# Norm statistics spread over the tiles, separate banks for the last outputs, and a new order of first loads in a two-layer Perceiver-style network

### What is the reference?

```python
def layernorm(x): return (x - mean(x)) / sqrt(var(x) + 1e-5)

def cross(xn, kv):                    # H = 16 heads, kv 128 x 64 per batch
    q_big = einsum('bshk,hkq->bshq', (xn @ Wq.T), w_kc_q)        # layer 1: rotary on q_big
    q_r = einsum('bshq,hqr->bhsr', q_big, W_qr)
    k_r = einsum('bld,hdr->bhlr', rope(kv), W_kr)
    attn = softmax(einsum('bhsr,bhlr->bhsl', q_r, k_r))
    ctx = einsum('bhsl,bld->bhsd', attn, rope(kv))
    return einsum('bhsd,hkd->bshk', ctx, w_kc_kv) @ Wo.T

x = x + cross0(layernorm(x), ctx)                    # folded weights, one pair of heads at a time
x = x + self_attention_with_cam_bias(layernorm(x))
x = x + ternary_ffn(layernorm(x))                    # w -> round(w / mean|w|), x -> int8
x = x + cross1(layernorm(x), ctx)
x = x + rotary_self_attention(layernorm(x))
x = x + gated_ffn_fp8(layernorm(x))
```

### What does the change do?

In the first projection the first pair's weights are loaded ahead of x, and x has one semaphore for each half. The product a of a pair is issued one step earlier, the transposes of x are split in two parts, the key groups move to later steps, the loads of the self attention's weights move to the last pair, and the loop over pairs is unrolled. In both cross attentions the layer norm's groups are pairs of tiles; each tile's statistics are taken in the step after its output was added, and only tile 7's are left to the next block. The outputs of the last two tiles get PSUM banks 0 and 1; the last one does its products with the high halves before the low halves are there. Two sizes of ternary weights are taken after the tile loop and the third in the self attention, whose means come two steps later. In the ternary network's last steps the statistics go tile by tile too, and the five parts of the second layer's first folding change their order.

```diff
+    def count(dve, t):
+        nc.vector.bn_stats(m.all_stats[:, t, :], m.x[:, t, :]).then_inc(counted, 1)
+    def aggregate(dve, t):
+        dve.wait_ge(counted, t + 1)
+        nc.vector.bn_aggr(m.all_moments[:, t, :], m.all_stats[:, t, :]).then_inc(aggregated, 1)
+    def variance(dve, q):
+        dve.wait_ge(aggregated, groups[q][1])
...
 # first projection
-    with eng.Fori(1, PAIRS // 2 - 1) as i:
+    for n in range(PAIRS):
+        step(n, n % 2, n // 2, n + 1 < PAIRS)
...
-        KEY_GROUPS = {1: (0, 1), PAIRS - 2: (2, 3)}
+        KEY_GROUPS = {PAIRS - 4: (0, 1), PAIRS - 3: (2, 3)}
...
-            for q in range(2):
-                rows = slice(q * TH, (q + 1) * TH)
-                sp.dma_start(m.x[:, rows, :], x_in[:, rows, :]).then_inc(x_loaded, 16)
-            sp.dma_start(m.ident[:], a["ident"]).then_inc(ident_loaded, 16)
...
                     sp.dma_start(dst[u][:], a[name][n]).then_inc(loaded[u], 16)
-                if isinstance(n, int) and n == 1:
+                if n == 0:
+                    for q in range(2):
+                        rows = slice(q * TH, (q + 1) * TH)
+                        sp.dma_start(m.x[:, rows, :], x_in[:, rows, :]).then_inc(x_loaded[q], 16)
+                    sp.dma_start(m.ident[:], a["ident"]).then_inc(ident_loaded, 16)
+                if n == 2:
                     keys.sync(sp)
+                if n == PAIRS - 1:
                     prep.load(sp)
...
                 if more:
-                    multiply_a(n + 1, v, i + u)
+                    multiply_b(n + 1, v)
                 project(n, u, 0)
+                if isinstance(n, int) and n == 0:
+                    for k in (2, 3):
+                        ln.transpose(pe, k)
                 if more:
-                    multiply_b(n + 1, v)
+                    multiply_m(n + 1, v)
                     multiply_o(n + 1, v)
-                    multiply_m(n + 1, v)
+                if later(n):
+                    multiply_a(n + 2, u, i + 2)
                 project(n, u, 1)
...
 # cross attention
-        ln = normalise_steps(nc, g, f"{tag}_ln")
+        ln = normalise_steps(nc, g, f"{tag}_ln", groups=[(2 * q, 2 * q + 2) for q in range(TILES // 2)])
...
-        mix_bank, out_bank = g.bank[4][:], g.bank[5][:, 0:D]
+        mix_bank = g.bank[4][:]
+        out_bank = [g.bank[k][:, 0:D] for k in (5,) * (TILES - 2) + (0, 1)]
...
-                    wait(pe, added, t)
+                    if t < TILES - 2:
+                        wait(pe, added, t)
...
+            def last_output():
+                t = TILES - 1
+                pe.wait_ge(mix_high, B)
+                for n in range(PAIRS):
+                    hi = ctx_hi[t % 2][:, n, :, :].rearrange("p b s -> p (b s)")
+                    nc.tensor.matmul(out_bank[t], hi, m.out_hi[:, n, :], start=(n == 0), stop=False)
+                    nc.tensor.matmul(out_bank[t], hi, m.out_lo[:, n, :], start=False, stop=False)
+                pe.wait_ge(mix_kept, B)
+                for n in range(PAIRS):
+                    lo = ctx_lo[t % 2][:, n, :, :].rearrange("p b s -> p (b s)")
+                    mm = nc.tensor.matmul(out_bank[t], lo, m.out_hi[:, n, :], start=False, stop=(n == PAIRS - 1))
+                mm.then_inc(out_done, 1)
...
-                if weights and 3 <= i < 6:
-                    weights.size_of(act, i - 3)
...
+            tile_loop(act, step)
+            if weights:
+                for k in range(2):
+                    weights.size_of(act, k)
...
-                if i == TILES - 1:
-                    ln.statistics(dve, 0)
+            def norm(i, u):
+                if u == 1 and 3 <= i < TILES + 2:
+                    dve.wait_ge(added, i - 2)
+                    ln.count(dve, i - 3)
+                    if i == TILES + 1:
+                        ln.scale(dve, 2)
+                if u == 0 and 4 <= i < TILES + 3:
+                    ln.aggregate(dve, i - 4)
+                    if i in SCALED:
+                        ln.variance(dve, SCALED.index(i))
+                    if i == TILES + 1:
+                        ln.variance(dve, 2)
+                    if i - 1 in SCALED:
+                        ln.scale(dve, SCALED.index(i - 1))
...
 # self attention of layer 0; that of layer 1 alike
+            ln.count(dve, TILES - 1)
...
-                if i == 0:
-                    ln.statistics(dve, 1)
+                if i == 1:
+                    prep.means(dve)
...
-                    ln.scale(dve, 1)
+                    ln.scale(dve, 3)
...
 # ternary network
-                    ln.statistics(dve, 1)
+                    ln.scale(dve, 0)
+                    dve.wait_ge(added, TILES - 1)
+                    ln.count(dve, TILES - 2)
+                    ln.aggregate(dve, TILES - 2)
+                    ln.variance(dve, 1)
```

More of the change, by code:

```diff
@@ L476, in _ @@
             pe.wait_ge(ident_loaded, 16)
-            ln.tensor(pe)
-            pair_loop(pe, step)
+            for k in (0, 1):
+                ln.transpose(pe, k)
+            multiply_a(1, 1, 1)
+            pair_loop(step)
         @block.scalar
@@ L503, in step @@
                 if more:
-                    keep_a(n + 1)
+                    keep_b(n + 1)
                 lat.high(act, n, u, 0)
+                if isinstance(n, int) and n == 0:
+                    for k in (2, 3):
+                        ln.high(act, k)
                 if more:
-                    keep_b(n + 1)
+                    keep_m(n + 1, v)
                     keep_o(n + 1)
-                    keep_m(n + 1, v)
+                if later(n):
+                    keep_a(n + 2)
                 lat.high(act, n, u, 1)
@@ L517, in _ @@
             keep_m(0, 0)
-            ln.scalar(act)
-            pair_loop(act, step)
+            for k in (0, 1):
+                ln.high(act, k)
+            keep_a(1)
+            pair_loop(step)
         @block.vector
@@ L534, in step @@
                 lat.low(dve, n, u, 0)
+                if isinstance(n, int) and n == 0:
+                    for k in (2, 3):
+                        ln.low(dve, k)
                 if more:
@@ L540, in step @@
                     keys.vector(dve, KEY_GROUPS[n])
-            dve.wait_ge(x_loaded, 32)
-            ln.vector(dve)
+            for q in range(2):
+                dve.wait_ge(x_loaded[q], 16)
+                ln.statistics(dve, q)
+            ln.scale(dve, 0)
+            keep_o(0)
             keep_m(0, 0)
-            keep_o(0)
-            pair_loop(dve, step)
+            ln.scale(dve, 1)
+            for k in (0, 1):
+                ln.low(dve, k)
+            pair_loop(step)
 def cross_attention(nc, g, tag, weights=None):
@@ L631, in output @@
                     for k, (lhs, rhs) in enumerate(factors):
-                        mm = nc.tensor.matmul(out_bank, lhs, rhs, start=(n == 0 and k == 0),
+                        mm = nc.tensor.matmul(out_bank[t], lhs, rhs, start=(n == 0 and k == 0),
                                               stop=(n == PAIRS - 1 and k == len(factors) - 1))
@@ L676, in step @@
                         exponentials(j, u, 1)
-            def after(i):
-                if weights and 3 <= i < 6:
-                    weights.size_of(act, i - 3)
[L681 to L684, removed]
+                    if middle and not head:
+                        ln.high(act, u)
+            tile_loop(act, step)
+            if weights:
+                for k in range(2):
+                    weights.size_of(act, k)
         @block.gpsimd
@@ L703, in step @@
                             op=ALU.mult).then_inc(normed, 1)
+                    if u == 0 and i in SCALED:
+                        ln.rstd(pool, SCALED.index(i))
             if weights:
@@ L706, in _ @@
             tile_loop(pool, step)
+            ln.rstd(pool, 2)
         @block.vector
@@ L1130, in tensor @@
     def tensor(pe, k):
-        if k < 4:
-            e, c = k // CC, k % CC
+        wait(pe, kept, k)
+        if k in LARGE:
+            e, c = LARGE[k]
             pe.wait_ge(g.r1_loaded[e], 16 * 6)
-            wait(pe, kept, k)
             for h in range(2):
@@ L1139, in tensor @@
         else:
-            wait(pe, kept, 4)
+            pe.wait_ge(g.r1_loaded[1], 16 * 6)
             for w in range(2):
@@ L1400, in _ @@
                 if i == TILES:
-                    ln.statistics(dve, 0)
+                    ln.count(dve, 0)
                 if i == TILES + 1:
-                    ln.scale(dve, 0)
+                    dve.wait_ge(added, TILES - 2)
+                    for t in range(1, TH):
+                        ln.count(dve, t)
+                    for t in range(TH):
+                        ln.aggregate(dve, t)
+                    ln.variance(dve, 0)
+                    for t in (TH, TH + 1):
+                        ln.count(dve, t)
+                        ln.aggregate(dve, t)
 def load_rotary_pair(nc, g, eng, n, u):
@@ L1679, in low @@
```

(8 more changed lines are left out.)

98 lines of the change are left out of this document (53 added, 45 removed).

### Where does the old version spend its time?

How to read it: one execution, slowest core, us unless ns; L and a number is a source line. 1 busy time by engine, 2 the same in 40 slices (tenths; PEclk the granted TensorE clock), 3 DMA queues, 4 the chain that set the end, 5 groups by cost and what they waited for, 6 DMA issues and landing times. The chain is left out here.

```text
span 807.6 us, 16000 instructions
## 1 busy us (share of the span) xinstructions
PE 693.7 (86%) x5487; PEld 464.3 (57%) x5490; DVE 588.5 (73%) x1152; ACT 426.2 (53%) x1314; POOL 370.3 (46%) x313
## 2 busy tenths in 40 slices
PE   4998799889566669999995999779999999999786
PEld 3664566579324434344432677447777777777544
DVE  3366787766678746666575788798888898888577
ACT  1365789525257622222244788236555555559764
POOL 3500554347136404344485555256676676666200
PEclk9999899999869859999999999999999999999989
DMA  9445000000030030522010000012221233130001
GB/s 242 121 138 202 1 2 1 1 2 1 1 91 1 1 110 1 148 100 92 1 39 1 2 2 2 1 40 61 60 58 40 59 113 112 44 107 23 1 1 54
DMA packets 33572, 41.92 MB, mean 52 GB/s; under 512 B 15072, under 2 KB 23264, under 8 KB 32608
## 3 DMA queue, kind: packets, MB, share of 16 engines
q1 hardware_dynamic: 33504, 41.06, 17.1%
HBM read 40.00 MB, written 1.05 MB: 51 GB/s over the span
## 5 line engine op out<-in xcount | busy, mean ns | idle before, releaser
L2003 POOL TENSOR_TENSOR ra_direct<-ra_direct,ra_crossed 128x512 f32<-128x512 f32 x64 | 81.3, 1270 | 78.7 <-DVE ra_crossed L2179 78.5
L661 ACT ACTIVATE c_probs<-bank,c_neg_max 128x128 f32<-128x128 f32 x256 | 91.6, 388 | 26.3 <-DVE c_neg_max L740 26.3
L2179 DVE SCALAR_TENSOR_TENSOR ra_crossed<-bank,ra_bias,ra_sin 64x512 f32<-64x512 f32 x128 | 96.0, 750 | 1.9
L700 POOL TENSOR_TENSOR c_probs<-c_probs,c_inverse 128x512 f32<-128x512 f32 x64 | 66.7, 1043 | 63.1 <-DVE c_inverse L715 63.1
L1468 POOL TENSOR_TENSOR r_turned<-r_times_a,r_times_b 128x1024 f32<-128x1024 f32 x24 | 56.4, 2350 | 72.2 <-DVE r_times_b L1667 72.2
L661 ACT ACTIVATION_READ_ACCUMULATOR c_probs<-bank,c_neg_max 128x1 f32 x256 | 58.1, 227 | 0.0
L2131 ACT ACTIVATE ra_probs_t<-bank 64x256 f32<-64x256 f32 x64 | 24.2, 379 | 60.8 <-PE bank L2073 60.5
L1746 POOL TENSOR_TENSOR ra_w_lo<-ra_raw,ra_w_hi 128x768 f16<-128x768 f32 x32 | 52.7, 1647 | 0.0
L2137 ACT ACTIVATE ra_probs<-ra_masked,ra_neg_max 128x64 f32<-128x64 f32 x128 | 43.1, 338 | 17.2 <-DVE ra_neg_max L2199 17.1
L58 PE MATMUL bank<-xt_hi,ra_w_hi 128*128 128x512 f16 x128 | 49.3, 385 | 1.6 <-DVE ra_crossed L2179 0.9
L58 PE MATMUL bank<-xt_lo,ra_w_hi 128*128 128x512 f16 x128 | 48.9, 382 | 0.0
(11 more groups left out here) (271 smaller groups left out, 2092.5 us busy)
## 6 DMA issues: line engine op xcount, KB each, us to landing
ra_raw<-l_attn_w_dram SPq DMA_DIRECT2D x32, 384.0 KB, 3.1
wq<-l_wq_dram SPq DMA_DIRECT2D x16, 256.0 KB, 2.8
wo<-l_wo_dram SPq DMA_DIRECT2D x16, 256.0 KB, 3.2
wkcq<-l_wkcq_dram SPq DMA_DIRECT2D x16, 192.0 KB, 3.0
ra_wo<-l_attn_wo_dram SPq DMA_DIRECT2D x1, 2048.0 KB, 9.7
wqr<-l_wqr_dram SPq DMA_DIRECT2D x16, 96.0 KB, 3.1
x_res<-x_dram SPq DMA_DIRECT2D x2, 512.0 KB, 4.6
wkv<-l_wkv_dram SPq DMA_DIRECT2D x16, 64.0 KB, 2.9
```

Source lines behind the costliest of these rows:

```text
L661: e = nc.scalar.activation(probs[u][:, n, :], score_bank[u][q][:, n - q * HP, :], ACT.Exp, bias=neg_max[u][:, n:n + 1], accum_out=total[u] ...
L700: nc.gpsimd.tensor_tensor(out=probs[u][:, at, :], in0=probs[u][:, at, :], in1=inverse[u][:, at].unsqueeze(2).broadcast_to([P, HP, L]), op= ...
L2003: nc.gpsimd.tensor_tensor(out=direct[e][k][:], in0=direct[e][k][:], in1=crossed[k][:], op=ALU.add).then_inc(roped, 1)
L2179: ins = nc.vector.scalar_tensor_tensor(dst[out_lo:out_lo + rows].rearrange("p t (b s) -> p (t b) s", b=2), src[lo:lo + rows], bias[e][lo:l ...
```

### How fast was the old version?

| | |
|---|---|
| median of 3 runs | 806.4 us (803.45 to 808.24) |
| profiled execution: its time, its span | 809.39 us, 807.6 us |
| TensorE / VectorE / ScalarE / GpSimd busy | 693.7 / 588.5 / 426.2 / 370.3 us |
| mean granted TensorE clock | 0.954 |
| a weight tile wo (256 KB), issue to landing | 3.2 us |

### What happened to the run time?

New time over old: 0.9838, so faster.

The kernel after took 791.82 us (791.06 to 794.29, 4 runs) against 804.92 us (801.41 to 808.24, 4 runs) of the kernel before on the same chip: a ratio of 0.9838, with an interval of 0.9801 to 0.9875, or 13 us less. The profiled execution took 794.29 us, its span 792.1 us; against the span of before that is 15.5 us less, and these 15.5 are what the traces can be asked about.

A forecast was written before the change was run, and what follows sets the result against it. The prediction took hand-overs, no single engine, to bound the changing stretches. Start -3, cross ends -7, following starts -3, sizes -1 and longer tile steps +3 sum to -11: 795 us from 806.4, range 787 to 803.

The forecast's parts named there:

- the ternary network's end: End of the ternary network: the change there was claimed to be worth little, with no term in the sum.
- longer tile steps: Tile steps: each gets longer by 0.4 to 0.6 us of VectorE work; where it shows, +3 us in all.
- The two cross ends: Ends of both cross attentions: half of VectorE's 3.5 us (1.75) plus the bank's wait, -3.4 us an end, -7 for two.
- The output's own bank: End of each cross attention: TensorE's wait of 1.62 us for the one output bank before the last output goes.
- The two following blocks' starts: Starts of both self attentions: one tile's statistics stay instead of four, some -1.5 us each with aggregation, -3 for two.
- The sizes: Ternary weight sizes, one taking 1.95 us on ScalarE between exponentials: of three, about 1 us was paid there, -1.
- The start: First projection: weights ahead of x bring the first product some 3.5 us earlier, late x takes back half a microsecond: -3.
- The rival: Pair loop and tiles: about a microsecond's load wait per pair, moved VectorE work fully on the chain: 811 us; slower 0.04.

### Why the forecast held, and which terms did not

The forecast was 795 us, in a range of 787 to 803, from a sum of -11; measured were 791.82 against 804.92 us, -13. **The main cause of the gain is the forecast one: the statistics and the scaling of tiles left VectorE's chain at the end of the two cross attentions and at the start of the two blocks behind them.** In the traces the one step that held a block of statistics and scaling fell from 10.40 to 7.27 us at both ends. With that part alone the kernel took 799.82 us instead of 809.29 (ratio 0.9865, interval 0.9773 to 0.9957). The rest is about -5 us from the first projection (803.27 instead of 809.29 with it alone, ratio 0.9939, interval 0.9901 to 0.9978), -2.8 from the moved sizes as the trace has it, and about +4 given back at the ternary network's end; with 10.9 for the first part by its ratio these add to about -14.7, within what the intervals leave. The first part is the largest by the medians and in the traces (10.5 us, against 6.1 for the first projection), but the intervals of the two ratios overlap. That the whole came within 2 us of the forecast is partly luck: longer tile steps (forecast +3, measured nothing) and the ternary network's end (forecast as nothing, measured about +4) were both wrong, in opposite directions.

**The two cross ends, forecast -7.** Right in mechanism, a little small. The changed kernel's lead grows by 4.7 us from the fifth to the last tile of the first cross attention, and by 3.6 in the second; the difference of 1.1 lies in one step that took either 6.4 or 7.5 us in the kernels with the old end. Two thirds and more of it is one step, from the fifth to the sixth tile: 10.4 us before, 7.27 after, 3.1 less in both cross attentions. That is the step which held the statistics of four tiles (1.41) and their scaling (2.09), 3.50 us of VectorE. The forecast took half of these 3.5 as gain. Nearly all of it was: VectorE was busy for 9.73 of the step's 10.4 us, and TensorE waited 2.14 us for it. The output's own bank, forecast at 1.62 for each end, is less: TensorE's wait of 1.62 did vanish, but the last step got shorter by about 0.75 only (3.37 to 2.63). The two mis-sizings went in opposite directions and hid each other. The bank was not run by itself, and the split of the last output acts in the same step.

**Longer tile steps, forecast +3.** This failed. In the first cross attention with the sizes in place, a tile step was 9.41 us with and without a single 0.42 us statistics in it, and in the second one 8.46 and 8.47. TensorE is busy for the whole of such a step (8.46 us), and VectorE waits 0.30 us for it just where the 0.42 us statistics now stand; the next copy starts 1.58 us after the reduction in both kernels. VectorE's work of one tile fits there; a block of four does not. The step of the reasoning that failed is the one that charged moved work at a fixed share of its duration instead of asking which engine the step waits for, and whether the other one has an idle place in it.

**The two following blocks' starts, forecast -3.** Measured -2.0 (first self attention) and -0.5 (rotary self attention). The first is as forecast and a little more; in the second the single statistics of 0.43 that remains still stands behind the handover, and a third of the expected gain came.

**The sizes, forecast -1.** Mis-sized: each of the three lengthened its tile step by 0.94 us (9.41 against 8.47), -2.8 together. One took 1.95 us on ScalarE, so half of each was paid. They were not run by themselves; the trace has them at three separate steps, and with the other parts of the cross attention changed and the sizes left where they were, the 9.41 stayed.

**The start, forecast -3.** Measured were about -5, and the mechanism was wrong: the gain hangs on the new order of the products, to which the forecast gave no term, so that its size was near is luck. The step that failed: the first product starts some 3.5 us earlier, x comes later and takes half a microsecond of that back, and 3 reach the end. The product did start 3.1 earlier. But moving the weights ahead of x by itself made the kernel 11 us slower (820.3, ratio 1.0135, interval 1.0058 to 1.0212), since x then arrived when GpSimd rotated the keys, and VectorE's scaling of the eight tiles took 8.69 us instead of 2.84. With the keys' loads moved behind it, the same order of loads was worth nothing (ratio 1.0014, interval 0.9961 to 1.0066): the first folding began 1.7 us earlier, but x and with it the first projection product came 1.9 us later. The new order of the products alone brought 0.9975 (interval 0.994 to 1.0011), both together 0.9939; between the order alone and no change the times are not clear of noise. What the traces show is when TensorE goes from its lower to its higher rate (1.2 and 2.4 GHz by the spacing of its products): the same 512-column product takes 0.63 us until 37 to 53 us after the start in all four profiles with the old order of the products, and until 24 to 27 in all four with the new one. The late keys are not the reason: the kernel with weights first, late keys and the old order changes late. From there to the end of the projection it takes 0.38. Why the old order gets there later isn't settled: in both orders TensorE is busy nearly without a gap before the change, and the kernel before works from 23.3 to 37 us without a long wait.

**The ternary network's end, forecast as worth little.** It very likely costs: with the old end put back into the changed kernel it took 787.96 us against 791.82, measured apart. In the trace 2.0 us are lost between the fifth rounded tile and the last addition, and 0.5 at the handover: the small foldings got ahead of the seventh tile, and the last addition waits behind the scaling of four tiles on VectorE. A lower granted clock in that stretch (0.68 against 0.76) may be part of the 2.0; no run separates the two. Why the difference in time is some 1.5 us larger than this isn't shown.

**The rival, that each pair waits about a microsecond for its weights and the moved work lies on the chain in full (811 us).** It came true in small part. In the changed kernel four pairs waited for their load, for 0.20, 0.23, 0.26 and 0.77 us; with the changed first projection alone two did, for 0.50 and 1.13. At the higher rate a pair took 6.07 to 6.15 us with the three short waits in it and 6.61 with the long one, against 6.32 before. The moved work did not lengthen the tile steps.

**What stays open.** About 2 us of the lead are given back between the first rotary product and the end of the program (17.7 to 15.5), all of it between the rotary block's two additions to x (18.5 ahead at the first, 15.9 at the second). No run was made for that. With the changed first projection alone, and nothing changed in that block, 1.7 us of the lead are lost between the same two additions, and in the five kernels with that block as before this stretch took 111.4 to 113.7 us (113.9 in the changed one), so it need not belong to the change.

### What carries over to other kernels?

When work of a fixed size is to be moved on an engine that is idle for short times in every step, find in one step's timeline which engine the step waits for, and look for an idle place of the other one: here a piece that found such a place was free, and a block that didn't was paid nearly in full; a fixed share of its duration was right for neither. Before a load is put in front of another, ask what the delayed data will meet when it comes, on every engine that works in SBUF at that time. And mark the same instruction in both traces through the whole program: a list of leads shows in a few lines where a sum of right size was made of wrong terms.

### What was not expected of the hardware?

VectorE's scaling of eight 128x256 tiles in SBUF took 2.84 us by itself, and 8.69 us while GpSimd multiplied and added 128x1024 tiles in SBUF: the first four tiles took 0.41 us each and the last four, from 18.93 us on, 2.30, 1.34, 1.34 and 2.49. Each of these ended 0.15 us behind one of GpSimd's instructions of 2.34, 1.30, 1.29 and 2.34 us, and GpSimd's product and sum of 128x1024 take 2.34 to 2.36 us in the kernel before too. The Trainium skill, page "SBUF — State Buffer", section "SBUF: two separate sides", says that VectorE and GpSimd share a pair of ports which one instruction locks as a whole; these rows agree: each VectorE instruction ends just behind a whole instruction of GpSimd, and GpSimd hardly slows down.

TensorE ran the first 16 to 45 us of its products at its lower rate. The 512-column products started every 0.427 us, which is 1.2 GHz, and later every 0.215, which is 2.4 GHz, while the granted clock in the records was 1.00 in both stretches; the durations are the better witness here. In the kernels with the new order of the first foldings the change came 16 to 19 us after the first product, in those with the old order 27 to 45 us after it. The times show it too: the kernel before spreads over 11.3 us (802.83 to 814.1) and the old order with early weights over 11.6, the new order over 5.1 and 6.5. The Trainium skill, page "TensorE: Matmul & The Clock Gate", Part 1, gives the same two intervals for a 512-column product (426.7 and 215.7 ns).
